# An audio tower on one core: all five instruction streams put in a new order, and two small VectorE maps issued as scalar_tensor_tensor

## What was changed

Every engine's stream is written anew: `opening()` holds the first stages, `body(i)` runs for `i` of 2 to 5, and `closing()` is the rest, written out in full. No work is added or dropped, and no semaphore or buffer; the constants get one more column (`ZERO`). The boundary of an iteration lies elsewhere: conv0's first phase, `mlp1(., 2)` and `x_transposes` now stand at its end. `queries`, `scores` and all eight rounds of `topk` go to the next iteration, behind `conv2(gd, 0)`; `conv3` stands ahead of `pool`. In TensorE's stream the consumer of a small result stands further behind its producer: between `total`, `cumsum` and `shares` there are conv1 and conv0 pieces in both kernels, but they are cut elsewhere. `overs` and `ln_apply` become scalar_tensor_tensor with one operand broadcast. Of the long streams, TensorE's body and the first part of VectorE's are shown; removed lines of the bodies stand above in the kernel before.

```diff
--- before.py
+++ after.py
@@ -68,7 +68,8 @@
 STACK = ROWNO + 1
 LOWROW = STACK + PT
 LOWBIAS = LOWROW + 1
-NCONST = LOWBIAS + 1
+ZERO = LOWBIAS + 1
+NCONST = ZERO + 1
 
 CEN = TAPS0 + 4
 GAIN, OFFS = CEN, CEN + 5
...
@@ -555,185 +575,600 @@
 
             pe.wait_ge(s_dset, 5)
 
+            def opening():
+                quad_form(0, 0)
+                var0(0, 0)
+                spread0(0, 0)
...
             def body(i):
...
+                ga, gb, gc, gd, ge, gf, gg = (i - s for s in range(-1, 6))
+                if i <= 4:
+                    pe.wait_ge(s_quadx, 2 * gc + 2)
+                conv0(gc, 0, 1)
+                pe.wait_ge(ns[1]["eps"], 4 * gd + 3)
+                var(1, 4 * gd + 4, 1)
+                if 0 <= ge < NG:
                     mlp1(ge, 3)
...
+                pe.wait_ge(s_h0l, 16 * gc + 1)
+                conv0(gc, 0, 2)
+                pe.wait_ge(ns[1]["eps"], 4 * gd + 4)
+                spread(1, 4 * gd + 3)
+                pe.wait_ge(s_h0l, 16 * gc + 2)
+                conv0(gc, 0, 3)
+                conv2(gd, 0)
+                pe.wait_ge(s_h0l, 16 * gc + 4)
+                var0(gc, 1)
+                if 0 <= gf < NG:
+                    queries(gf)
+                conv0(gc, 0, 4)
+                pe.wait_ge(ns[1]["z"], 4 * gd + 3)
+                spread(1, 4 * gd + 4, 1)
+                if 0 <= gf < NG:
+                    scores(gf)
+                if 0 <= ge < NG:
+                    mlp2(ge, 0)
+                pe.wait_ge(s_eps0, 2 * gc + 2)
+                conv0(gc, 0, 5)
+                pe.wait_ge(ns[1]["z"], 4 * gd + 4)
+                var(2, 2 * gd + 1)
+                if 0 <= ge < NG:
+                    mlp2(ge, 1)
+                pe.wait_ge(s_h0l, 16 * gc + 5)
+                conv0(gc, 0, 6)
+                pe.wait_ge(s_h0l, 16 * gc + 6)
+                spread0(gc, 1)
+                spread(2, 2 * gd + 1)
+                if 0 <= ge < NG:
+                    pe.wait_ge(s_g2, 4 * ge + 1)
+                    mlp2(ge, 2)
+                pe.wait_ge(s_xs, 2 * gc + 2)
+                conv0(gc, 0, 7)
+                conv2(gd, 1)
+                if 0 <= ge < NG:
+                    mlp2(ge, 3)
+                if 0 <= gf < NG:
                     values(gf)
...
+                pe.wait_ge(s_h0l, 16 * gc + 8)
+                quad_form(gb, 0)
+                pe.wait_ge(ns[2]["sq"], 2 * gd + 2)
+                conv1(gc, 0, 0, range(0, 4))
+                var(2, 2 * gd + 2)
+                if 0 <= ge < NG:
+                    mlp3(ge)
+                conv1(gc, 0, 0, range(4, 8))
+                spread(2, 2 * gd + 2)
+                if 0 <= ge < NG:
+                    total(ge)
+                if 0 <= gf < NG:
                     e_transposes(gf)
...
+                conv1(gc, 0, 1, range(0, 4))
+                conv0(gc, 1, 0)
+                if 0 <= ge < NG:
+                    cumsum(ge)
+                if i <= 2:
+                    pe.wait_ge(s_quadx, 2 * gb + 1)
+                conv0(gc, 1, 1)
+                if 0 <= gf < NG:
                     attend(gf)
...
+                conv1(gc, 0, 1, range(4, 8))
+                if 0 <= ge < NG:
+                    shares(ge)
+                pe.wait_ge(s_h0l, 16 * gc + 9)
+                conv0(gc, 1, 2)
+                pe.wait_ge(s_h0l, 16 * gc + 10)
+                conv0(gc, 1, 3)
+                if 0 <= ge < NG:
                     f_transposes(ge)
...
+                var(1, 4 * gc + 1)
+                if i >= 3:
+                    pe.wait_ge(s_wmat, ge + 1)
+                conv3(gd)
+                pe.wait_ge(ns[1]["eps"], 4 * gc + 1)
+                var(1, 4 * gc + 2, 1)
+                pe.wait_ge(s_h0l, 16 * gc + 11)
+                conv0(gc, 1, 4)
+                if 0 <= ge < NG:
+                    pool(ge)
+                if 0 <= gf < NG:
                     x2_transposes(gf)
...
+                pe.wait_ge(s_h0l, 16 * gc + 12)
+                conv0(gc, 1, 5)
+                pe.wait_ge(ns[1]["eps"], 4 * gc + 2)
+                spread(1, 4 * gc + 1)
+                var(3, gd + 1)
+                pe.wait_ge(s_h0l, 16 * gc + 13)
+                conv0(gc, 1, 6)
+                if 0 <= gf < NG:
                     ffn_in(gf)
...
+                pe.wait_ge(s_h0l, 16 * gc + 14)
+                conv0(gc, 1, 7)
+                if 0 <= ge < NG:
                     var(4, ge + 1, blocks=2)
...
+                pe.wait_ge(ns[1]["z"], 4 * gc + 1)
+                spread(1, 4 * gc + 2, 1)
+                spread(3, gd + 1)
+                pe.wait_ge(s_h0l, 16 * gc + 16)
+                var0(gb, 0)
+                if 0 <= gf < NG:
                     ffn_layer(gf, 0)
...
+                conv1(gc, 1, 0, range(0, 4))
+                if 0 <= ge < NG:
                     spread(4, ge + 1, blocks=2)
...
+                spread0(gb, 0)
+                conv1(gc, 1, 0, range(4, 8))
+                conv1(gc, 1, 1, range(0, 4))
+                pe.wait_ge(s_xs, 2 * gb + 1)
+                quad_form(gb, 1)
+                if 0 <= gf < NG:
                     ffn_layer(gf, 1)
...
+                mlp1(gd, 0)
+                mlp1(gd, 1)
+                if 0 <= gf < NG:
+                    ffn_out(gf)
+                conv1(gc, 1, 1, range(4, 8))
+                var(1, 4 * gc + 3)
+                conv0(gb, 0, 0)
+                pe.wait_ge(s_g1, 4 * gd + 1)
+                mlp1(gd, 2)
+                if 0 <= ge < NG:
+                    if i >= 4:
+                        pe.wait_ge(s_res, gf + 1)
                     x_transposes(ge)
...
+
+            def closing():
...
@@ -841,114 +1276,337 @@
                 do(wch[:, t, :], wc_raw[:, t, :], ACT.Copy).then_inc(s_wch, 1)
 
             sc.wait_ge(s_const, 32)
-            conv_high(0)
+
+            def opening():
+                x_high(0, 0)
+                conv_high(0)
+                relu0(0, 0, 0)
+                relu0(0, 0, 1)
+                relu0(0, 0, 2)
+                relu0(0, 0, 3)
+                relu0(0, 0, 4)
...
@@ -1147,8 +1805,10 @@
                 link = chain(s_chain["over"], 1 + GB, g)
                 link(V.tensor_copy(cums[:, :], pM[1][:, 0:GB]))
                 for b in range(GB):
-                    link(V.tensor_scalar(over[:, b, :], cst[:, RAMP:RAMP + TN + 1], cums[:, b:b + 1], 0.0,
-                                         ALU.add, ALU.max), b == GB - 1)
+                    link(V.scalar_tensor_tensor(out=over[:, b, :], in0=cst[:, RAMP:RAMP + TN + 1],
+                                                scalar=cums[:, b:b + 1],
+                                                in1=cst[:, ZERO:ZERO + 1].to_broadcast([128, TN + 1]),
+                                                op0=ALU.add, op1=ALU.max), b == GB - 1)
                 V.tensor_tensor(diff[:, :, :], over[:, :, 0:TN], over[:, :, 1:TN + 1], ALU.subtract)\
                     .then_inc(s_over, 1)
 
@@ -1171,8 +1831,9 @@
                 ve.wait_ge(s_lr[which], g + 1)
                 need(ve, s_lxp[which], g)
                 for b in range(GB):
-                    x = V.tensor_scalar(dst[:, b, :], src[:, b, :], mv[which][:, b, 0:1], lr[which][:, b:b + 1],
-                                        ALU.subtract, ALU.mult)
+                    x = V.scalar_tensor_tensor(out=dst[:, b, :], in0=src[:, b, :], scalar=mv[which][:, b, 0:1],
+                                               in1=lr[which][:, b:b + 1].to_broadcast([128, D]),
+                                               op0=ALU.subtract, op1=ALU.mult)
                 x.then_inc(s_lx[which], 1)
 
             h_rows = h[:, 0:GB * D].rearrange("p (b n) -> p b n", b=GB)
...
@@ -1238,147 +1899,436 @@
                 V.tensor_tensor(res[:, :, :], pT[:, 0:GB * D].rearrange("p (b d) -> p b d", b=GB), hc[:, :, :],
                                 ALU.add).then_inc(s_res, 1)
 
+            def opening():
+                quad_x(0, 0)
+                root0(0, 0)
+                spread_0(0, 0)
+                scale_x(0, 0)
+                conv_means(0)
+                conv_centre(0)
+                quad_x(0, 1)
+                low0(0, 0, 0)
+                low0(0, 0, 1)
+                low0(0, 0, 2)
+                low0(0, 0, 3)
+                root0(0, 1)
...
             def body(i):
...
+                ga, gb, gc, gd, ge, gf, gg = (i - s for s in range(-1, 6))
+                low0(gc, 0, 0)
+                eps(1, 4 * gd + 4, 1)
+                low0(gc, 0, 1)
+                low0(gc, 0, 2)
+                if 0 <= ge < NG:
+                    low1(ge, 2)
+                low0(gc, 0, 3)
+                if 0 <= ge < NG:
+                    low1(ge, 3)
+                norm(1, 4 * gd + 3)
+                root0(gc, 1)
+                norm(1, 4 * gd + 4, 1)
+                spread_0(gc, 1)
+                if 0 <= gf < NG:
+                    topk(gf, 0)
+                low0(gc, 0, 4)
+                if 0 <= gf < NG:
```

(403 more changed lines are left out.)

1457 lines of the change are left out of this document (994 added, 463 removed).

## The computation

```python
def _cnorm(x, g, b):                       # over the 128 channels
    m = jnp.mean(x, axis=1, keepdims=True)
    v = jnp.var(x, axis=1, keepdims=True, ddof=1)
    return (x - m) * jax.lax.rsqrt(v + EPS) * g[None, :, None] + b[None, :, None]
...
h = relu(_cnorm(_conv(x, conv0_w, conv0_b, 5, 3), n0_w, n0_b))
h = relu(_cnorm(_conv(h, conv1_w, conv1_b, 4, 2), n1_w, n1_b))
h = relu(_cnorm(_conv(h, conv2_w, conv2_b, 2, 1), n2_w, n2_b))
h = relu(_cnorm(_conv(h, conv3_w, conv3_b, 2, 1), n3_w, n3_b))
f = transpose(h, (0, 2, 1))                # 128 tokens of 128 channels
z = gelu(f @ mlp_w1 + mlp_b1)              # 512 wide
z = gelu(z @ mlp_w2 + mlp_b2)
imp = sigmoid((z @ mlp_w3 + mlp_b3)[..., 0]) + TEMP
imp = imp / sum(imp, axis=1, keepdims=True) * (T / FACTOR)
cs = cumsum(imp, axis=1)
p = maximum(cs[:, :, None] - arange(Tn)[None, None, :], 0.0)
pc = pad(p, ((0, 0), (0, 0), (0, 1)))
d = pc[:, :, :-1] - pc[:, :, 1:]
wmat = d - pad(d, ((0, 0), (1, 0), (0, 0)))[:, :-1, :]
h = relu(_cnorm(transpose(einsum('btn,btc->bnc', wmat, f), (0, 2, 1)), n4_w, n4_b))
h = h + attention(_layernorm(h))           # scores masked to each row's upper half
h = h + routed_ffn(_layernorm(h))          # 2 layers, 16 experts, one shared
```

## The kernel as it stood

| what | value |
|---|---|
| time, median of 3 runs (lowest to highest) | 862.43 us (862.25 to 864.88) |
| the profiled execution: its own time, its span | 859.45 us, 857.6 us |
| granted TensorE clock, mean of the span | 0.887 |
| busy: TensorE (PE) | 759.4 us, 89% |
| busy: VectorE (DVE) | 480.8 us, 56% |
| busy: ScalarE (ACT) | 337.3 us, 39% |
| busy: GpSimd (POOL) | 276.0 us, 32% |
| PE busy in 0 to 80 us | 49.8 us |
| PE busy in 80 to 720 us | 623.97 us |
| PE busy in 720 to 857.6 us | 95.6 us |

### One profiled run, no edit

The page is one execution under the profiler, slowest core; times in us unless marked ns, Lnnn a source line. Parts: engine busy times, 40 slices in busy tenths (PEclk is TensorE's granted clock), DMA queues, the critical chain, the costliest instruction groups (busy, mean ns, idle before and its releaser), DMA issues. The chain is left out here.

```text
span 857.6 us, 11579 instructions
## 1 busy us (share of the span) xinstructions
PE 759.4 (89%) x3785; PEld 614.1 (72%) x3785; DVE 480.8 (56%) x1709; ACT 337.3 (39%) x577; POOL 276.0 (32%) x393
## 2 busy tenths in 40 slices
PE   4389898999899999999999999999989998887826
PEld 2267677887787788787878788778877887765614
DVE  5245435354496535955594348764775376275270
ACT  1122324543355415444544425633563346233211
POOL 2213334441543224332533143424342344220100
PEclk9996899998999869999999679999999999677555
DMA  5010240210011002010201002000200010010100
GB/s 174 25 35 17 67 133 4 87 31 4 28 57 34 0 1 78 14 34 1 71 20 34 0 21 71 22 14 7 75 15 12 19 39 1 7 50 1 50 6 7
DMA packets 26860, 29.25 MB, mean 34 GB/s; under 512 B 7936, under 2 KB 20656, under 8 KB 26544
## 3 DMA queue, kind: packets, MB, share of 16 engines
q1 hardware_dynamic: 26800, 28.51, 11.1%
HBM read 16.57 MB, written 3.28 MB: 23 GB/s over the span
## 5 line engine op out<-in xcount | busy, mean ns | idle before, releaser
L348 PE MATMUL pA<-h,wch 128*128 128x512 f32 x640 | 217.7, 422 | 4.4 <-POOL h L1394 4.4
L348 PEld LDWEIGHTS pA<-h,wch 128*128 128x128 f32 x640 | 122.5, 197 | 38.1 <-issue 8.5
L348 PE MATMUL pA<-h,wcl 128*128 128x512 f32 x320 | 130.5, 408 | 0.0
L742 ACT ACTIVATE h<-pZ 128x512 fp32r<-128x512 f32 x128 | 74.8, 597 | 135.6 <-PE pZ L348 135.2
L1078 DVE SCALAR_TENSOR_TENSOR h<-pZ,h 128x512 fp32r<-128x512 f32 x128 | 86.0, 686 | 70.1 <-ACT h L742 68.9
L1390 POOL TENSOR_TENSOR rstd<-vare,cst 128x4 f32<-128x4 f32 (+1 forms) x64 | 62.4, 976 | 170.1 <-DVE vare L1085 170.1
L348 PE MATMUL pZ<-xst,w0s 101*128 101x512 f32 x128 | 66.2, 543 | 24.9 <-DVE h L1078 12.7
L348 PEld LDWEIGHTS pA<-h,wcl 128*128 128x128 f32 x320 | 62.7, 196 | 15.7
L742 ACT ACTIVATE y<-y,vec 128x512 f32<-128x512 f32 (+1 forms) x64 | 50.1, 785 | 58.7 <-DVE y L1090 58.7
L1394 POOL TENSOR_SCALAR h<-y 128x512 fp32r<-128x512 f32 x48 | 32.1, 669 | 114.5 <-ACT y L742 98.5
L1418 POOL TENSOR_TENSOR h<-y,h 128x512 fp32r<-128x512 f32 x48 | 60.3, 1263 | 1.5
(11 more groups left out here) (176 smaller groups left out, 1326.9 us busy)
## 6 DMA issues: line engine op xcount, KB each, us to landing
wr<-sums SPq DMA_DIRECT2D x64, 128.0 KB, 2.0
xst<-xh SPq DMA_DIRECT2D x64, 66.0 KB
xt<-in_x SPq DMA_DIRECT2D x16, 176.0 KB
xst<-xl SPq DMA_DIRECT2D x32, 66.0 KB
wr<-in_wr SPq DMA_DIRECT2D x2, 1024.0 KB, 5.6
sums<-wr SPq DMA_DIRECT2D x2, 1024.0 KB, 4.9
xst<-xh SPq DMA_DIRECT2D x32, 44.0 KB
g<-in_wconv SPq DMA_DIRECT2D x1, 1024.0 KB, 8.7
```

The costliest lines, as they stand in the source:

```text
L348: return nc.tensor.matmul(out, lhs, rhs, start=start, stop=stop)
L742: return nc.scalar.activation(out, in_, func, **k)
```

## Timing with the edit

Change in run time: -5.5%.

The kernel after takes 813.04 us (median of 4 runs, 810.75 to 816.69) against 862.34 us before; the ratio is 0.945 (95% interval 0.938 to 0.952). The profiled execution took 810.75 us, with a span of 809.0 us. TensorE is busy for 722.2 us, with the same 3785 matmuls that took 759.4 us before, and stands still for 86.8 us instead of 98.2 us. Three quarters of the gain are thus less *busy* time with unchanged work. The kernel before varied from 851 to 870 us over all calls, so ratios, and the times given beside them, go by the executions within 1.5% of the fastest of the same kernel in the same call, which also leaves out one of 1068 us, at a mean clock of 0.63, of the kernel with one stall put back.

A forecast was written before the change was run, and what follows sets the result against it. TensorE was taken to bound the kernel from 80 to 720 us. Waits for differences 8 us, other stalls 4, clock 8, opening 1 and tail 1 make 22 us off, hence 841 us, range 824 to 860 us.

The forecast's parts named there:

- TensorE bounds the middle, and its small gaps are what the order can remove: From 80 to 720 us: TensorE 97% busy; about 8 us of waits for pooling differences and 4 us of other stalls go.
- Half of the clock's losses come back, 8 us: Two or three stretches of 80 us at granted clock 0.85, 12 us lost in one; one half counted as regained, 8 us.
- Short stalls buy the low clock: TensorE, 80 to 720 us: half clock comes from short stalls, not the work; a stretch at 0.85 gives away 12 us.
- A scalar_tensor_tensor shortens each instruction of the ramp: VectorE's ramp: four instructions from 516 to 277 ns, 1.0 us per group; with layer norms 2.0 us, 16 us in all.
- The tail of 137 us, with the serial chain of the last group, gives 1 us: Tail of 137 us: the last group keeps its serial chain, and the tail gets 1 us shorter.
- The opening gives 1 us, as the scaling of x comes ahead of the weights' means: First 80 us: about 1 us shorter because x is scaled ahead of the weights' means.
- The road to a slower kernel: Each group: TensorE waits for VectorE at the exponentials' transposes, clock falls every second group; near 872 us; slower by over 0.3%: 0.14.

The follow-up runs named there:

- the three attempts at the old order: Kernel before with the share product later, plus one more TensorE move, one VectorE move, or two VectorE moves: 846.92, 847.93 and 854.27 us.

## Looking back

### Why the prediction was wrong in size and right in direction

The forecast was 22 us off the 862 us of the kernel before, to 841 us within 824 to 860 us; 49 us went, to 813 us.

The main cause of the 49 us is the new order of the streams. The new order with the old tensor_scalar instructions took 815.7 us, against 813.0 us with both changes and 862.3 us before; the new instructions in the old order took 865.3 us, beside 856.6 us for the kernel before (851.0 to 868.7 us over all its executions in that call). Over four equal periods in the middle, from group 1 to group 5, 38.4 us of it show: 11.5 us of gaps on TensorE and about 22 us lost to half clock are gone.

The new order also spares ScalarE 14 loads of its function tables (17 instead of 31, each of 1283 ns, 18 us in all). No run separates them from the rest of the order. They aren't enough by themselves: with the same 17 loads, the new order with two stalls put back took 843 us. And in the kernel before TensorE has no recorded wait for ScalarE from 158 to 640 us.

- *TensorE bounds the middle, and its small gaps are what the order can remove.* Right. 12 us of gaps were counted, and from group 3 to group 7 they fell from 12.6 us (366.55 less 353.96) to 0.6 us. The stock was misread, though: 16 us of standing still and 97% busy were read for 80 to 720 us, where it was 26 us (640 less 613.98) and 96%.
- *Half of the clock's losses come back, 8 us.* This step was mis-sized and is the largest part of the error. Some 22 us came back in four periods alone: two of them were 11.1 us longer than the others before, and after none exceeds the shortest by more than 1.7 us. The sum doesn't come out either: at its own price of 12 us for a stretch of 80 us at 0.85, half of two or three such stretches is 12 to 18 us, not 8.
- *Short stalls buy the low clock.* Only partly borne out. In the old order, the share product moved behind one variance and one conv0 phase gave 848 us against 857 us, and of the 12.2 us that its four periods lost in one profiled execution of each only 2.1 us were gaps. In the new order one stall of 1.3 us put back in six groups cost hardly more than itself (about 824 us). Two cost 30 us (843 us), 16 us of it the waits themselves, yet with 2.7 us of gaps per period the clock stood at 1.00 in three of four. In the kernel before, the same wait of 1.1 us was followed by 28 us at a mean clock of 0.57 in one period and by 28 us at 1.00 in the next. So a short stall isn't enough; that the arrangement of the gaps and of the work about them decides is a guess that no run settles. The Trainium skill, "TensorE: Matmul & The Clock Gate", section "A second HAM failure mode: psum-queue depth-cycling", tells of a kernel that cycles through PSUM banks and idles briefly between groups of matmuls, at which the clock goes back and forth between its two levels. The old order's alternation of 0.86 and 1.00 is of that kind; the three full-clock periods with two stalls do not show it.
- *A scalar_tensor_tensor shortens each instruction of the ramp (which makes the pooling differences from the running sums of the shares) from 516 to 277 ns, 1.0 us per group, and VectorE is relieved of 16 us in all.* Wrong. The price came from a row of the same size that ran elsewhere in time. In the old order the new form averaged 543 ns, with a median of 278 and a longest of 1328 ns, the relief of VectorE was 0.6 us (37.0 to 36.4 us), and the old form averages 250 ns in the new order. What sets the mean here is whether a long GpSimd instruction on SBUF runs beside it: the four took 2.29 us beside two of GpSimd's (2.0 us) in the old order, and about 1.1 us in the new one. The Trainium skill, "SBUF — State Buffer", section "Who interferes with whom", says that a VectorE instruction with two SBUF inputs contends with a GpSimd instruction that reads SBUF. The four that took 2.29 us beside GpSimd's difference of two SBUF tiles (1.35 us) agree.
- *The tail of 137 us, with the serial chain of the last group, gives 1 us.* Mis-sized. The last 74 us indeed stayed as they were (74.14 and 74.17 us), but the stretch from group 6's to group 7's sum of `f` went from 58.1 to 48.5 us: gaps from 10.9 to 8.5 us, and the clock from 0.77 to 0.85, worth about 6 us (0.23 x 58.1 less 0.15 x 48.5).
- *The opening gives 1 us, as the scaling of x comes ahead of the weights' means.* Wrong in sign. At the quadratic form of group 3 the new kernel is 5.4 us behind (with 11 more matmuls issued by then, 2.1 us of busy time). GpSimd makes the low part of x's second half at 51.8 us instead of 44.8 us, because in the new order ScalarE and GpSimd first take the second half of the convolution weights (1.06 and 2.40 us, begun at 48.3 us when VectorE has centred them), and TensorE waits 4.3 us for the stacked x, a wait that the kernel before doesn't have.
- *The road to a slower kernel: TensorE waits for the top-k in each iteration, and the clock falls once more in every second group, to 872 us.* It did not occur: no wait for VectorE's top-k is recorded in the middle. Nor does its price come out: four times 3 us of stalls and 12 us of clock is 60 us, which less the 22 us of gains would end near 900 us.

What stays open: which feature of the old order made its clock fall in every second period, and the 5 us in four periods that are recorded as busy time at full clock. The two full-clock periods before have 83.1 and 83.7 us of busy time, those after 82.1 us, with the same count of matmuls.

### What to carry to other kernels

Where the bounding engine looks 96% busy, compare its busy time per period at equal work, not its share: periods of unequal length at one count of matmuls show a loss that no wait lists. A small gap may then be worth several times its length, or just its length; only a run tells. Before an instruction is changed for its speed, look at its shortest and longest duration and at what the engine sharing its memory path does beside the long ones: moving it away can do what another form doesn't. In the three attempts at the old order a stall moved in one or two streams came up again at the next consumer; the new order, which moved all streams together, had none in the middle.

### What was not expected of the hardware

- With TensorE busy without a gap and no wait listed, its clock still fell in every second period of the kernel after, to 0.50 for 2 us in the one shown, at a cost of 1.7 us against the periods beside it. Stretches of 2 us (PE busy, granted clock, DMA share, GB/s):

```profile
376.00:378.00 2.00, 2.00 (x14) 0.83 0.00 0
378.00:380.00 2.00, 2.00 (x12) 0.50 0.03 8
380.00:382.00 2.00, 2.00 (x13) 0.81 0.00 0
```

- A scalar_tensor_tensor whose second input is one broadcast column still waits beside GpSimd: 1328 ns at the longest, 278 ns at the median.
- In the new order, where none of the ramp's instructions is drawn out (257 and 288 ns at the longest), they take 249 ns as tensor_scalar and 281 ns as scalar_tensor_tensor, so the new form is the slower one there. For the layer norms (128x64), whose tensor_scalar takes both of its small operands from columns, it is the faster one: medians of 279 ns against 304 and 307 ns.
